# Experts: GpSimd waits twice in a group for the last scattered store but one, in place of once for the whole group before

## What was changed

The stores now count on three semaphores: those with even k on `e_even`, those with odd k on one of two `e_odd` that alternate by group. GpSimd starts a group when all even stores of the groups before have landed and all odd stores up to two groups before; before k = 2 it waits for the landing of its own store k = 0. The waits of VectorE and SyncE ask for the same stores as before, on the new semaphores, and VectorE gets an increment of `go` behind each of its two.

```diff
-        e_st = [sem(f"e_st{u}") for u in range(2)]
+        e_even = sem("e_even")
+        e_odd = [sem(f"e_odd{u}") for u in range(2)]
...
-            for st in e_st:
-                sp.wait_ge(st, 16 * (NBLK * SLOT // P) // 2)
+            sp.wait_ge(e_even, 16 * (NBLK * SLOT // P) // 2)
+            for st in e_odd:
+                sp.wait_ge(st, 16 * (NBLK * SLOT // P) // 4)
...
             def e_back(g, u):
                 pool.wait_ge(e_y, g + 1)
-                wait(pool, e_st[u % 2], (g - u % 2) * 32)
+                wait(pool, e_even, g * (8 * KB))
                 pool.sem_inc(go, 1)
-                wait(pool, e_st[1 - u % 2], (g + u % 2) * 32)
+                wait(pool, e_odd[u % 2], (g - u % 2) * (4 * KB))
                 pool.sem_inc(go, 1)
                 for k in range(KB):
+                    if k == 2:
+                        pool.wait_ge(e_even, g * (8 * KB) + 16)
+                        pool.sem_inc(go, 1)
                     pool.indirect_dma_start(YD, bass.IndirectOffsetOnAxis(yi[:, u % 4, k:k + 1], 0),
-                                            yb[:, u % 4, k, :], None).then_inc(e_st[u % 2], 16)
+                                            yb[:, u % 4, k, :], None).then_inc(e_odd[u % 2] if k % 2 else e_even, 16)
...
             def e_out(g, u):
                 dve.wait_ge(e_down, g + 1)
-                wait(dve, e_st[u % 2], (g - 2 - u % 2) * 32)
+                wait(dve, e_even, (g - 3) * (8 * KB))
+                dve.sem_inc(go, 1)
+                wait(dve, e_odd[u % 2], (g - 2 - u % 2) * (4 * KB))
+                dve.sem_inc(go, 1)
                 dve.tensor_copy(yi[:, u % 4, :], xb.bitcast(U32)[:, u, :, D])
```

## The program it belongs to

```python
logits = xf @ Wr + br
topk_logits, topk_idx = jax.lax.top_k(logits, TOP_K)        # TOP_K = 2 of 64 experts
gates = jax.nn.softmax(topk_logits, axis=1)
combine = jnp.zeros((T, E), xf.dtype).at[jnp.arange(T)[:, None], topk_idx].add(gates)
for e in range(E):
    h = jax.nn.relu(xf @ W1[e] + b1[e])
    y = h @ W2[e] + b2[e]
    out = out + combine[:, e:e + 1] * y
```

## Where the time went without the edit

| What | Value |
|---|---|
| Profiled execution: its time / its span | 2461.87 us / 2460.1 us |
| Scattered stores (L1503), first to last start | 2048.2 to 2432.3 us, 224 stores |
| GpSimd in them | 219.4 us busy, 980 ns each |
| GpSimd idle before them, released by a store's landing | 111.7 us, 55 times |
| GpSimd idle before them, "issue" | 53.1 us, 165 times |
| Stretch 2100 to 2400 us: GpSimd idle, released by a store's landing | 86.2 us, 43 times |
| Same stretch: ScalarE before the weight copies, released by VectorE (L2046) | 88.8 us, 34 times |
| Same stretch: VectorE before the bias addition (L2026), released by "remote" | 174.5 us, 40 times |
| Granted TensorE clock in the stage | 0.50 |

### Profiler output for the unedited kernel

One profiled execution on the slowest core, in us unless ns is written; L12 is line 12 of the kernel. 1 busy time (PEld: TensorE's weight loads), 2 busy tenths in 40 slices (PEclk: granted clock), 3 DMA queues, 4 the chain that ended last, 5 costly groups with the idle time before them and its releaser, 6 DMA issues.

```text
span 2460.1 us, 55471 instructions
## 1 busy us (share of the span) xinstructions
PE 1800.5 (73%) x17723; PEld 1396.3 (57%) x17723; DVE 1667.0 (68%) x5137; ACT 1118.7 (45%) x3614; POOL 1067.9 (43%) x846
## 2 busy tenths in 40 slices
PE   5788897999999999999999456775333326656650
PEld 2366776777777777777777245554221215555550
DVE  0057773478888888888887589995888863333332
ACT  2477772244444444444443369884221115444430
POOL 0046660134443433443433322221677774555553
PEclk9889996699999999999998579878555555555555
DMA  9910000000000000000000000002300012111104
GB/s 284 274 60 0 0 0 1 1 2 2 2 0 0 0 0 0 0 0 0 0 0 1 1 1 1 1 0 114 92 22 21 21 66 58 43 40 40 41 27 165
DMA packets 79641, 84.93 MB, mean 35 GB/s; under 512 B 53792, under 2 KB 68256, under 8 KB 78240
## 3 DMA queue, kind: packets, MB, share of 16 engines
q1 hardware_dynamic: 66064, 66.50, 9.7%
q0 software_dynamic: 13312, 13.85, 1.7%
q10 hardware_dynamic: 144, 3.15, 0.3%
HBM read 55.78 MB, written 27.69 MB: 34 GB/s over the span
## 4 chain that ended last, share of the span: by engine, by line
PE 30%; DVE 23%; issue 16%; POOL 13%; another core or an unknown queue 8%; DMA 5%; ACT 3%; DVEq 1%; POOLq 0%; SPq 0%; ACTq 0%
POOL routed_rows L1488 8%; PE PS L698 5%; DMA arena<-in_x_dram 4%; PE PS L665 4%; PE PS L732 4%; PE PS L713 3%; POOL rstd L1389 2%; DVE XR L1644 2%; DVE XR L1844 1%; DVE arena L2026 1%; DVE arena L2040 1%; DVE XR L1640 1%; PE PS L747 1%; PE PS L772 1%
## 5 line engine op out<-in xcount | busy, mean ns | idle before, releaser
L1503 POOL DMA_INDIRECT expert_rows<-arena x224 | 219.4, 980 | 181.7 <-DMA expert_rows<-arena 111.7
L1112 ACT ACTIVATE arena<-PS 128x384 f32<-128x384 f32 (+2 forms) x376 | 162.8, 451 | 220.6 <-PE PS L665 69.9
L1640 DVE TENSOR_REDUCE XR<-PS 128x2 f32<-128x192 f32 (+2 forms) x768 | 173.9, 280 | 111.8 <-PE PS L698 111.8
L1488 POOL DMA_INDIRECT routed_rows<-XR,SLu x192 | 209.1, 1089 | 81.0 <-issue 74.2
L1359 ACT ACTIVATE XR<-arena 128x257 f32 x448 | 158.1, 408 | 181.0 <-DVE arena L2046 103.5
L698 PE MATMUL PS<-arena 32*128 32x96 f32 (+2 forms) x3072 | 235.8, 286 | 0.0
L698 PEld LDWEIGHTS PS<-arena 32*128 32x128 f32 x3072 | 200.0, 193 | 20.8
L2026 DVE TENSOR_TENSOR arena<-PS,XR 128x512 f32<-128x512 f32 x56 | 38.7, 692 | 240.0 <-remote 200.7
L1434 POOL TENSOR_TENSOR arena<-arena,mhalf 96x16 f32<-96x16 f32 x32 | 93.3, 2916 | 241.5 <-DVE arena L1686 241.5
L1148 ACT ACTIVATE XR<-PS 128x256 f32<-128x256 f32 x512 | 167.3, 380 | 67.5 <-PE PS L713 67.3
L1112 ACT ACTIVATE XR<-PS 128x384 f32<-128x384 f32 (+1 forms) x160 | 83.5, 523 | 225.6 <-PE PS L732 171.2
(11 more groups left out here) (309 smaller groups left out, 4765.6 us busy)
## 6 DMA issues: line engine op xcount, KB each, us to landing
arena<-in_x_dram SPq DMA_DIRECT2D x32, 784.0 KB, 10.6
arena<-in_t_experts_dram SPq DMA_DIRECT2D x8, 1028.0 KB, 12.3
routed_rows<-zt SPq DMA_DIRECT2D x14, 528.0 KB, 6.1
arena<-routed_rows SPq DMA_DIRECT2D x56, 132.0 KB
expert_rows<-arena POOLq DMA_INDIRECT x224
WP<-in_t_pack_dram SPq DMA_DIRECT2D x1, 3428.5 KB, 21.0
mixed_rows<-Hb SPq DMA_DIRECT2D x4, 768.0 KB
routed_rows<-XR,SLu POOLq DMA_INDIRECT x192
```

Source lines behind the costliest of these rows:

```text
L1112: return act.activation(dst, src, ACT.Identity, **kw)
L1488: pool.indirect_dma_start(XD, bass.IndirectOffsetOnAxis(SLu[:, u, k, b:b + 1], 0), XG[:, u, b, k, :], None).then_inc(scat[u], 16)
L1503: pool.indirect_dma_start(YD, bass.IndirectOffsetOnAxis(yi[:, u % 4, k:k + 1], 0), yb[:, u % 4, k, :], None).then_inc(e_st[u % 2], 16)
L1640: dve.tensor_reduce(negmax[:, p, j, :], PS[:, S_:S_ + 2, S_AT[j]:S_AT[j] + QB * (j + 1)], AX_X, ALU.max, negate=True).then_inc(b_max, 1)
```

## Measured

Change in run time: -1.1%.

The changed kernel took 2419.54 us (median of 4 runs, 2412.86 to 2432.92) against 2449.74 us before (median of 4 as well, 2443.28 to 2456.15): a ratio of 0.9888, with a 95% interval of 0.9846 to 0.9929, or 27 us less, between 17 and 38. It is faster, as forecast, but by half of the 54 us that were forecast.

A forecast was written before the change was run, and what follows sets the result against it. GpSimd's scattered stores were taken to bound the expert stage; a group falling from 6.84 to 5.85 us gains 0.99 us, over 55 groups 54 us, giving 2394 us, between 2380 and 2416 us.

The forecast's parts named there:

- the 54 us that were forecast: Expert stage: a gain of 0.99 us a group over 55 groups, all of it on the path.
- GpSimd sets the pace: Expert stage: GpSimd's four scattered stores limit it, a group taking about 6.84 us, the 384.1 us stretch over 56 groups.
- the others could follow: Expert stage: VectorE's additions can start 4.45 us apart, ScalarE needs about 4.9 us, both below the new 5.85 us.
- GpSimd's unchanged pace in the last groups: End of expert stage: GpSimd keeps its pace when other engines have nothing left to do, so the pace is its own.
- a landing wait costs 2.17 + 0.74 us: GpSimd's stores: 2.17 us from store start to landing, 0.74 us to take up the next group, 2.91 us in all.
- the second pair: Last two stores of a group: 2.91 us like the first two, so a group takes about 5.85 us.
- 0.99 us: Expert stage: gain of one group, from 6.84 to 5.85 us.
- the rows show nothing of the kind: Store landings: no sign of later landing; 2.68 us would eat the gain, 3.1 us make the kernel about 2494 us.

## Looking back

### Why the prediction was right in its direction and wrong in its size

**The main cause.** GpSimd's stores set the pace of the expert stage, and the change lets a group of them start earlier: the step from the last store of a group to the first of the next fell from 2.93 to 1.78 us in the quiet groups. With this eased start alone the stretch from the first to the last store fell from 384.1 to 322.8 us, and the kernel took 0.9766 (0.9711 to 0.9821) of its time before. The change's other half gives nearly half of that back: the new wait before the third store lengthens the step before it from 1.3 to 1.65 us, and alone it made the stretch longer, 403.2 us, and the kernel slower, 2466.48 us (one run). Both together make 350.5 us, 33.6 us less, in a kernel that measured 27 us faster (17 to 38).

**Right: GpSimd sets the pace, and the others could follow.** The prediction read this from GpSimd's unchanged pace in the last groups, when the others had nothing left to do. When GpSimd waited only for the group two before, a group fell to 5.05 us and the kernel to 0.9588 of its time (0.9535 to 0.9642). So no other engine limited at the 6.0 us of the changed kernel.

**Right: a landing wait costs 2.17 + 0.74 us from the start of the awaited store.** The first term is the time to the store's landing, the second what GpSimd needs from there to the start of the next store. The step from the first to the third store of a group was forecast at 2.91 us and measured 2.91 us. With the wait taken away and only the increment left the third store came 0.38 us earlier. The Trainium skill, "DMA: Bandwidth & Descriptors", section "Anatomy of one DMA — SWDGE (gpsimd) path", gives about 2.0 us as the fixed cost of such a transfer, most of it until the write is confirmed. On the total the trace, with 2.13 to 2.17 us, agrees. On the split it does not, for these indirect stores: in the median the first data packet began 1.54 us after the store's start, the last packet ended at 1.77 us, and the landing followed 0.36 us later.

**Wrong: the second pair was taken to cost the same 2.91 us.** The prediction made a group of two equal pairs of stores, each as long as one landing wait, which is 5.85 us, and took 0.99 us off a group of 6.84 us. From the third store to the next group are 1.31 + 1.78 = 3.09 us, and a quiet group takes 5.995 us against 6.805 us: 0.81 us saved, or 44.6 us over 55 groups, not 54. Of the missing 0.18 us, 0.145 us are the group after, longer than its 5.85 us because of the second pair; the rest is the group before, which in quiet groups takes 6.805 us and not 6.84. (The 384.1 us, over 55 groups and the last three steps, give 6.91 us a group, since the first eight groups and number 28 are longer.) One reason for the longer second pair lies in the chain of work: in a group with a late landing there are 0.20 us of queue work between the landing and the last 0.74 us, where the kernel before has 0.04 us, since the wait for the odd stores and one more increment stand behind the wait that ends last. The rest is small: in quiet groups the third store lands 2.18 us after its start in the mean, the first store 2.13 us. The third store itself took 1.05 us or more in 20 of 47 groups instead of 0.96, which I have not explained.

**Wrong: "the rows show nothing of the kind" about late landings.** The prediction took the landing of the last store, 2.17 us, for that of every store. In 11 of the changed kernel's groups the third store landed late, 2.67 to 3.46 us after its start, with 6.78 us for a group instead of 5.995, which is 8.6 us. The packets' records show what it met. In each of the 11 an instruction fetch of 8 or 16 KB falls among that store's packets, and one of the store's 16 data packets started only as that fetch ended, 0.3 to 0.8 us later than usual. The row loads had ended before these packets began, so they were not the cause. From the end of the late packet to the landing are then 0.59 to 0.80 us instead of 0.36, which stays unexplained. A loop of four groups in place of eight, in which the fetches disappear, took the long groups away and the stretch down from 350.5 to 338.9 us.

In the kernel before, the awaited last store had its packets done 1.77 us after its start in the median and 1.78 us at the 90th percentile, while the second store, for which no one waited, took 2.46 us in the median: it was issued as the next group's rows were being loaded. The third store, for whose landing the change makes GpSimd wait, took 1.77 us there in the median but 2.16 us at the 90th percentile, behind the same kind of fetches: that could have been seen in the trace of the kernel before. The old wait happened to stand at a quiet moment, and the new one does not.

The Trainium skill, "Runtime: NRT & Kernel Launch", section "Instruction fetch mechanics", says that a taken branch to code outside a small window forces a fetch; the trace agrees, with 20 fetch packets in 200 us of the long loop and none of the short one. Of code that runs on in order it says that crossing into the next block costs one small step, mostly hidden. What the fetches cost the engines' own instruction streams no run here measures; a landing that an engine waits for was not shielded from them.

**The sum.** 44.6 us from the quiet pace, less 8.6 us for the long groups, less 1.7 us because the first eight groups gained less, plus 1.2 us in group 28, less 1.8 us in the last group: 33.7 us, against 33.6 us measured. All terms are read from the store starts that give the stretch too, so that the sum must close; it says where the time lies, not why. The step from the first to the second store is about 3.1 us, in place of 1.27, once in the last group of the changed kernel. It is so in all five kernels that have the new semaphores, and in none of the three that have not; what causes it is open.

**What stays open.** The timed difference (27 us, 17 to 38) is too rough to hold against the 33.6 us of the stretch, because the start of the stage moves by up to 25 us from one profile to the next. VectorE's idle time stands before the bias addition with a "remote" releaser before the change, and before the copy of the indices with a store's landing after it. The change is not the reason: in the kernel before with the loop of four groups it stands before that copy too, 191.4 us. I did not find out why the label moved.

### What to carry to other kernels

Count each wait for a landing as its full latency from the awaited store's start, and ask how many store times of 1.27 us, the awaited store's own among them, lie ahead of the store that waits. Here one covers less than half of 2.91 us, two cover 2.54 us of it, and a whole group more covers all, so that one wait placed a whole group back (2353.28 us) beats two cleverly placed ones (2419.54 us). Before a wait is moved to another transfer, look at that transfer's landing, not at that of the one awaited so far: loads and instruction fetches share its engines, and a latency that nobody waits for shows in no row. Try each half of such a change alone.

### What the runs showed of the hardware

- A semaphore wait that has been met when GpSimd's queue reaches it is free: store to store 1.27 us with two waits and an increment in between, as without any. A store behind a wait that is met late starts 0.78 us after the landing, and 0.94 us after it where one more wait and increment follow; the profile calls the last 0.74 us of it "issue".
- The code of a loop can load the DMA engines in steady state: 20 fetch packets in 200 us with eight groups in the loop, none with four. One packet of 8 KB took 0.58 us, one of 16 KB 1.00 us, and in the 11 late stores 15 of 16 data packets were on time: the store landed with the one that stood behind the fetch.
- The register instruction that computes a wait's value can carry another wait. In every second group of the changed kernel a register instruction stands between the two waits ahead of the first store; the step into those groups was 1.81 us, into the others 1.75 us. No run moved that instruction alone.
